# Narrow attention scores of a fused two-layer decoder: fp32 matmuls on two row quarters of the array in place of stacked and split operands

## The chip, the cores and the metric

One Trainium2 chip, all 8 of its cores. Each core runs the same program on its own 8 of the 64 batch items, with no traffic between the cores. The metric is the device time of the slowest core in microseconds (us). PE is TensorE (matmuls), DVE is VectorE, ACT is ScalarE, POOL is GpSimd, SP is SyncE, which issues the DMAs here. PSUM has 8 banks of 512 fp32 columns in each of 128 partitions.

## The reference, cut to what matters

The program is two pre-norm decoder layers: x (64 x 128 tokens x 128 channels) goes through self attention, cross attention to a context of 77 tokens, and a feed-forward part, twice. Three of the four attentions have 16 heads of 8 channels ("narrow"): the self attention of layer 0 (causal), the self attention of layer 1 (with a relative-position bias) and the cross attention of layer 1 (with a mask over the context). The fourth has heads of 64 channels ("wide").

```
# each narrow attention; H = 16 heads, D = 8 channels each
q, k, v = (split into heads of) layernorm(x) @ W + b        # k, v from the context in the cross attention
scores  = einsum('bhqd,bhkd->bhqk', q, k) * scale + bias or mask
attn    = softmax(scores)
x       = x + einsum('bhqk,bhkd->bhqd', attn, v) @ W_proj + b_proj
```

## The kernel before, in words

A core's 8 items are worked on as 4 pairs. The six phases (self0, cross0, moe, self1, cross1, columns) follow one another; `NarrowChain` runs self0 alone and self1 and cross1 as one chain of 8 pairs. Time is cut by hand into steps, and each step into four quarters r = 0 to 3. In a step three pairs are under way: `front` (normalise, transpose, project q, k and v), `middle` (scores and softmax) and `back` (values, output projection). The methods `tensor`, `scalar`, `vector`, `gpsimd` and `sync` of `NarrowChain` write each engine's queue in that fixed order, and semaphores tie the queues together; where two phases overlap, `write_quarter` deals out their parts in turn. So the order on each queue is fixed in the program, and an instruction that waits holds back all that is queued behind it on its engine.

The scores of a pair come in 4 chunks, one for each quarter: 8 heads of one item, 128 queries by 8 x 128 keys (8 x 78 in cross1), two PSUM banks of 4 heads each. How they are made in the kernel before:

- `project_qk` writes q and k of the pair (heads along the partitions, 8 channels each) to bank 0; `round_qk` (ACT, L551 and L552) adds the bias and rounds to fp32r into `hi`; `low_halves` (DVE, L619 and L622) takes the rest into `lo`.
- `stack_k` and `stack_q` (PE, L430 and L432) multiply `hi` and `lo` by the 0/1 matrices `sel`: for each group g of 4 heads, a row of 128 partitions in which every head's 8 channels stand four times (high and low halves against each other). Each of the two is 8 fp32r matmuls, into banks 2 and 3.
- `copy_k` (ACT, L578) and `copy_q` (ACT, L559) bring the stacks to SBUF, and `spread_keys` (SP, L380) copies each quarter of the key stack by DMA into the block-diagonal `k_wide`, which POOL has set to zero (`zero_keys`, L306).
- `scores` (PE): for each bank a bf16 matmul that writes the mask (L466; in self1 two fp32r ones write the bias, L463 and L464), then one fp32r matmul of 128 rows by up to 512 columns (L468).
- `find_max` (DVE, L593) and `subtract_max` (DVE, L600) work on one bank each, so four DVE instructions a chunk; the banks are 4 and 5, each filled again as soon as it is subtracted.

Behind them stand `exp_scores` (ACT, L532), eight transposes a chunk (`transpose_probs`, PE, L478), `copy_probsT` (ACT, L539), eight matmuls with values on 32-column strips of the array (`weigh_values`, PE, L494), and the sums, heads and output projection (L503, L516, L522). `transpose_heads` also waits for `copy_xnT` (ACT, L565), because both use bank 0. The first quarter of cross0 is woven into the last step of self0, and columns into the end of cross1.

## Time and profile before

| | |
|---|---|
| median of 3 runs | 449.63 us (448.97 to 450.12) |
| time of the profiled execution | 449.99 us |
| its span (first to last instruction) on the slowest core, core 4 | 448.2 us |
| spans of the 8 cores | 443.4 to 448.2 us |
| PE / DVE / ACT / POOL busy, of the span | 90% / 75% / 51% / 29% |
| self0, first scores matmul to the last chunk's | 24.7 to 89.1 us |
| self1 and cross1, the same | 287.3 to 401.6 us |

The profile is of one execution. Durations of PE matmuls are modelled to the end of the pipeline, so what two matmuls cost in a row is read from the distance of their starts; busy shares of PE say little about room that is left.

### The profile page before, as it was taken

To read this page: it belongs to the slowest core of one execution; us is meant where nothing else is said; L and a number is where in the kernel's file an instruction comes from. 1 tells how busy PE (TensorE), PEld (TensorE's weight loads), DVE (VectorE), ACT (ScalarE), POOL (GpSimd) and SP (SyncE) were. 2 spreads that over 40 slices of the span, in tenths; PEclk is the share of its full clock that TensorE was granted. 3 is DMA by queue.
4 is the path that set the end of the run, shared out by engine and by line. 5 is a ranking of instruction groups with operands and counts; after the bars stand their busy time and mean duration, and the time that the engine had idled before them with its cause. 6 is when DMAs were issued, how large, how long until landed. Compare 5 with 4: busy or idle time off the path is not lost.

```text
span 448.2 us, 9541 instructions; the slowest of 8 cores (443.4 to 448.2 us)
## 1 busy us (share of the span) xinstructions
PE 404.1 (90%) x3553; PEld 343.0 (77%) x3553; DVE 337.2 (75%) x885; ACT 230.6 (51%) x357; POOL 131.8 (29%) x198
## 2 busy tenths in 40 slices
PE   0789998989999998979999999999999999988984
PEld 0556776768798986869999999888888877865664
DVE  7469787969786877675667784788878876784875
ACT  1249774362643556262132333386676767786332
POOL 5501091012321564220256633510100111023442
PEclk9999999999999999999999999999999999999699
DMA  5512220000360000030141002022021011100001
GB/s 134 168 30 49 55 50 6 2 9 1 97 192 3 1 2 0 1 71 1 18 111 50 1 0 49 2 48 56 1 55 38 9 30 31 30 0 2 2 12 35
DMA packets 24233, 16.32 MB, mean 36 GB/s; under 512 B 8955, under 2 KB 22587, under 8 KB 23804
## 3 DMA queue, kind: packets, MB, share of 16 engines
q1 hardware_dynamic: 24188, 15.72, 14.4%
q8 instruction: 28, 0.46, 0.4%
q14 instruction: 17, 0.14, 0.1%
HBM read 9.70 MB, written 0.54 MB: 23 GB/s over the span
## 4 chain that ended last, share of the span: by engine, by line
PE 69%; DVE 14%; ACT 8%; issue 7%; DMA 2%; SPq 0%; POOLq 0%; DVEq 0%; ACTq 0%; POOL 0%
PE banks L478 8%; PE banks L1346 6%; PE banks L494 5%; PE banks L1060 3%; PE banks L1331 3%; PE banks L1332 3%; PE banks L1333 3%; PE banks L1024 3%; PE banks L468 3%; PE banks L430 3%; PE banks L432 2%; PE banks L1049 2%; PE banks L1035 2%; PE banks L1755 2%; PE banks L463 2%
## 5 line engine op out<-in xcount | busy, mean ns | idle before, releaser
L128 POOL TENSOR_TENSOR var_eps<-moments,eps_col 128x2 f32<-128x2 f32 x24 | 4.7, 196 | 165.0 <-DVE moments L123 165.0
L1391 ACT ACTIVATE moe_gate<-banks 128x512 f32<-128x512 f32 x32 | 19.1, 597 | 54.4 <-PE banks L1333 54.4
L593 DVE TENSOR_REDUCE narrow_b_row_max<-banks 128x4 f32<-128x512 f32 (+1 forms) x64 | 36.1, 581 | 12.6 <-PE banks L468 12.1
L1457 DVE TENSOR_TENSOR moe_hidden<-moe_gate,banks 128x512 f32<-128x512 f32 x32 | 21.9, 686 | 23.3 <-ACT moe_gate L1391 23.0
L539 ACT COPY narrow_b_probsT<-banks 128x1024 f32<-128x1024 f32 (+1 forms) x32 | 32.3, 1009 | 12.2 <-PE banks L478 11.7
L950 POOL TENSOR_TENSOR cross_probs<-cross_exps,cross_inv_sums 128x616 f32<-128x616 f32 x16 | 19.5, 1218 | 60.3 <-DVE cross_inv_sums L1217 60.3
L1346 PE MATMUL banks<-moe_wd,moe_hidden 128*128 128x128 f32 x256 | 34.5, 278 | 1.6 <-DVE moe_weighted L1441 1.1
L478 PE MATMUL banks<-ident,narrow_b_probs 128*128 128x128 f32 (+1 forms) x256 | 34.2, 276 | 1.7 <-ACT narrow_b_probs L532 1.2
L600 DVE TENSOR_TENSOR narrow_b_shifted<-banks,narrow_b_row_max 128x512 f32<-128x512 f32 (+1 forms) x64 | 35.4, 575 | 0.1
L1346 PEld LDWEIGHTS banks<-moe_wd,moe_hidden 128*128 128x128 f32 x256 | 31.2, 191 | 2.6 <-issue 1.8
L478 PEld LDWEIGHTS banks<-ident,narrow_b_probs 128*128 128x128 f32 (+1 forms) x256 | 28.3, 144 | 5.8 <-ACT narrow_b_probs L532 2.9
L593 DVE TENSOR_REDUCE narrow_a_row_max<-banks 128x4 f32<-128x512 f32 x32 | 21.0, 686 | 13.4 <-PE banks L468 13.3
L1116 ACT ACTIVATE cross_exps<-cross_shifted 128x616 f32<-128x616 f32 x16 | 11.5, 717 | 35.7 <-DVE cross_shifted L1184 35.7
L532 ACT ACTIVATE narrow_b_probs<-narrow_b_shifted 128x1024 f32<-128x1024 f32 (+1 forms) x32 | 28.7, 897 | 0.4 <-DVE narrow_b_shifted L600 0.4
L1178 DVE TENSOR_REDUCE cross_row_max<-banks 128x4 f32<-128x308 f32 x32 | 14.8, 475 | 13.7 <-PE banks L1024 13.5
L468 PE MATMUL banks<-narrow_b_k_wide,narrow_b_q_stack 128*128 128x512 f32 (+1 forms) x64 | 24.5, 404 | 0.0
L1129 ACT COPY cross_probsT<-banks 77x1024 f32<-77x1024 f32 x16 | 16.1, 1008 | 13.8 <-PE banks L1035 13.7
L494 PE MATMUL banks<-narrow_b_probsT,narrow_b_v 128*32 128x128 f32 (+1 forms) x512 | 20.6, 278 | 1.2 <-ACT narrow_b_probsT L539 0.8
L1331 PE MATMUL banks<-moe_xnT_hi,moe_gate_hi 128*128 128x256 f32 x64 | 20.6, 322 | 1.1 <-ACT cross_probsT L1129 1.1
L1024 PE MATMUL banks<-cross_k_wide,cross_q 128*128 128x154 f32 x128 | 21.5, 294 | 0.0
L600 DVE TENSOR_TENSOR narrow_a_shifted<-banks,narrow_a_row_max 128x512 f32<-128x512 f32 x32 | 21.0, 681 | 0.0
L539 ACT COPY narrow_a_probsT<-banks 128x1024 f32<-128x1024 f32 x16 | 16.2, 1010 | 7.8 <-PE banks L478 7.7
(307 smaller groups left out, 1254.1 us busy)
## 6 DMA issues: line engine op xcount, KB each, us to landing
narrow_a_k_wide<-narrow_a_k_stack SPq DMA_DIRECT2D x16, 128.0 KB, 2.5
narrow_b_k_wide<-narrow_b_k_stack SPq DMA_DIRECT2D x16, 128.0 KB, 2.5
narrow_b_k_wide<-narrow_b_k_stack SPq DMA_DIRECT2D x16, 78.0 KB, 2.2
moe_gate_raw<-in_moe_gate SPq DMA_DIRECT2D x1, 1024.0 KB, 6.9
moe_up_raw<-in_moe_up SPq DMA_DIRECT2D x1, 1024.0 KB, 10.5
moe_wd<-in_moe_down SPq DMA_DIRECT2D x1, 1024.0 KB, 13.7
self_natural<-bias_lines SPq DMA_DIRECT2D x1, 1024.0 KB, 6.5
x_all<-in_x SPq DMA_DIRECT2D x4, 128.0 KB, 7.8
```

Source lines behind the costliest of these rows:

```text
L468: pe.matmul(bank, self.buf.q_stack[:, p % 2, g, u * TOK:(u + 1) * TOK], self.buf.k_wide[:, p % 2, g, u, :, 0:self.KP], start=False, stop=T ...
L478: last = pe.transpose(self.banks_probsT[0:self.KL, h * TOK:(h + 1) * TOK], self.buf.probs[:, chunk % 2, h, 0:self.KL], self.core.ident[:, :])
L494: last = pe.matmul(self.bank_pv[32 * j:32 * j + 32, half * TOK:(half + 1) * TOK], self.buf.v[0:self.KL, p % 2, u, QUADS * half + j, odd, : ...
L532: act.activation(self.buf.probs[:, chunk % 2, :, 0:self.KL], self.buf.shifted[:, chunk % 2, :, 0:self.KL], ACT.Exp).then_inc(self.s.probs_ ...
L539: act.copy(self.buf.probsT[0:self.KL, chunk % 2, :], self.banks_probsT[0:self.KL, :]).then_inc(self.s.probsT_ready, 1)
L593: dve.tensor_reduce(self.buf.row_max[:, r % 2, heads], self.banks_score[:, heads, 0:self.KL], AX.X, ALU.max).then_inc(self.s.max_ready, 1)
L600: dve.tensor_tensor(self.buf.shifted[:, r % 2, heads, 0:self.KL], self.banks_score[:, heads, 0:self.KL], self.buf.row_max[:, r % 2, heads] ...
L950: pool.tensor_tensor(self.probs[:, r % 2, :, :], self.exps[:, r % 2, :, :], self.inv_sums[:, r % 2, :].unsqueeze(2).to_broadcast([TOK, 8, ...
L1024: last = pe.matmul(self.banks_score[:, 4 * b + 2 * n:4 * b + 2 * n + 2, 0:CTX], self.q[:, par, tile, u * TOK:(u + 1) * TOK], self.k_wide[: ...
L1331: pe.matmul(out, self.w_hi[which][:, tile, :], self.xnT_hi[:, m % 2, :], start=True, stop=False)
L1346: last = pe.matmul(self.bank_down[m % 2][:, at:at + C], self.hidden[:, e % 2, f, u * TOK:(u + 1) * TOK], self.wd[:, e * F_TILES + f, :], s ...
L1457: dve.tensor_tensor(self.hidden[:, e % 2, :, :], self.gate[:, e % 2, :, :], self.bank_up[e % 2].rearrange("p (f t) -> p f t", f=self.F_TILES),
```

## The change

The stacks, the halves, the selection matrices and the DMA that spreads the keys go. `copy_qk` (ACT) now writes q with its bias to SBUF in fp32, and k four times into `k_wide`: for copy j, the scale `head_rows[:, j]` and the bias `k_bias[:, j]` keep only the partitions of every fourth head and set the others to zero. `scores` multiplies 32 partitions (4 heads) of q by the same 32 of `k_wide`, in fp32, for the two groups of a chunk one after the other: partitions 0 to 31 and 32 to 63, or 64 to 95 and 96 to 127. The bias or mask matmuls (`bias_scores`) now stand ahead of both. The two banks of a chunk are taken as one: one `find_max` and one `subtract_max` for 8 heads. Even chunks use banks 4 and 5, odd ones 2 and 3; in the last pair of a chain (`lean_pairs`) all use 4 and 5, since the next phase needs 2 and 3. At the program's start, identity and weights are loaded ahead of the other inputs, and the memsets of `sel` and `k_wide` are gone.

```diff
-    def stack(self, pe, p, which, first_col, width, psum_sem):
-        for g in range(GROUPS):
-            out = self.banks_stack[:, g, 0:width]
-            pe.matmul(out, self.core.sel[:, 2 * which, g, :], self.buf.hi[:, p % 2, first_col:first_col + width],
-                      start=True, stop=False)
-            last = pe.matmul(out, self.core.sel[:, 2 * which + 1, g, :], self.buf.lo[:, p % 2, first_col:first_col + width],
-                             start=False, stop=True)
...
+    def bias_scores(self, pe, p, chunk):
+        c = (self.base + p) * 4 + chunk
...
+        wait_for(pe, self.s.shifted_ready, c if p in self.lean_pairs or (chunk == 0 and p - 1 in self.lean_pairs) else c - 1)
...
+    def scores(self, pe, p, chunks):
+        if chunks[0] == 0:
+            wait_for(pe, self.s.qk_ready, self.base + p + 1)
+        for chunk in chunks:
+            u = chunk // 2
+            for b in range(2):
+                bank, g = self.banks_of(p, chunk)[:, b * QUADS:(b + 1) * QUADS, 0:self.KP], 2 * (chunk % 2) + b
+                rows = slice(32 * g, 32 * g + 32)
+                last = pe.matmul(bank, self.buf.q[rows, p % 2, u * TOK:(u + 1) * TOK],
+                                 self.buf.k_wide[rows, p % 2, u, :, 0:self.KP], start=False, stop=True)
+            last.then_inc(self.s.score_psum, 1)
...
-    def round_qk(self, act, p):
+    def copy_qk(self, act, p):
...
+        act.activation(self.buf.q[:, p % 2, :], self.bank_front[:, 0:256], ACT.Identity, bias=self.cols[:, 0:1])
+        keys = self.bank_front[:, 256:256 + 2 * self.KP].rearrange("p (u k) -> p u k", u=2)
+        for j in range(QUADS):
+            last = act.activation(self.buf.k_wide[:, p % 2, :, j, 0:self.KP], keys, ACT.Identity,
+                                  bias=self.k_bias[:, j:j + 1], scale=self.core.head_rows[:, j:j + 1])
...
-        "units": [(narrow.q_stack_ready, 4)],
-        "scores": [(narrow.shifted_ready, 32)],
+        "units": [(narrow.shifted_ready, 12)],
+        "scores": [(narrow.shifted_ready, 16)],
...
-                    if (step, r) == (3, 3):
+                    if (step, r) == (4, 0):
                         cross0.setup_tensor(pe)
```

Three places show how the queues change. The first is PE's queue in quarter 2 of the first step with scores in self0 (`narrow_a` are the buffers of self0, `banks` is PSUM). Before:

```order
L466 MATMUL banks<-self_mask_bf,ident_bf 128x512
L468 MATMUL banks<-narrow_a_k_wide,narrow_a_q_stack 128x512
L466 MATMUL banks<-self_mask_bf,ident_bf 128x512
L468 MATMUL banks<-narrow_a_k_wide,narrow_a_q_stack 128x512
L430 MATMUL banks<-narrow_a_hi,sel 128x256
L432 MATMUL banks<-narrow_a_lo,sel 128x256
...
L478 MATMUL banks<-ident,narrow_a_probs 128x128 x8
L402 MATMUL banks<-ident,narrow_a_xn 128x128 x2
```

And with the change (L431 is the mask, L443 the scores on 32 rows, L454 the transposes of the probabilities, L384 those of the next pair's input, L470 the values):

```order
L431 MATMUL banks<-self_mask_bf,ident_bf 128x512 x2
L443 MATMUL banks<-narrow_a_k_wide,narrow_a_q 128x512 x2
L454 MATMUL banks<-ident,narrow_a_probs 128x128 x8
L384 MATMUL banks<-ident,narrow_a_xn 128x128 x2
L431 MATMUL banks<-self_mask_bf,ident_bf 128x512 x2
L443 MATMUL banks<-narrow_a_k_wide,narrow_a_q 128x512 x2
```

The eight stack matmuls that stood between the scores and the transposes are gone; the transposes follow the scores at once.

The second place is ACT's queue in quarter 2 of the third step with a front in self0, before:

```order
L545 COPY narrow_a_sumsT<-banks 128x256
L532 ACTIVATE narrow_a_probs<-narrow_a_shifted 128x1024
L539 COPY narrow_a_probsT<-banks 128x1024
L559 CAST narrow_a_q_stack<-banks 128x1024
L539 COPY narrow_a_probsT<-banks 128x1024
L565 COPY narrow_a_xnT<-banks 128x256
L532 ACTIVATE narrow_a_probs<-narrow_a_shifted 128x1024
```

and with the change:

```order
L521 COPY narrow_a_sumsT<-banks 128x256
L508 ACTIVATE narrow_a_probs<-narrow_a_shifted 128x1024
L515 COPY narrow_a_probsT<-banks 128x1024 x2
L541 COPY narrow_a_xnT<-banks 128x256
L508 ACTIVATE narrow_a_probs<-narrow_a_shifted 128x1024
```

The copy of the query stack between the two copies of transposed probabilities is gone; the exponential still stands ahead of both.

The third place is the beginning of SP's queue, the loads, before:

```order
L146 DMA x_all<-in_x 128x2x128
L281 DMA self_w<-in_self_w 128x512
L282 DMA self_cols<-in_self_cols 128x3
L283 DMA self_bo_wide<-in_self_b 128x128
L290 DMA self_mask_raw<-in_causal 128x128
L143 DMA ident<-in_identity 128x128
L146 DMA x_all<-in_x 128x2x128 x3
```

and with the change:

```order
L148 DMA x_all<-in_x 128x2x128
L144 DMA ident<-in_identity 128x128
L145 DMA head_rows<-in_head_rows 128x4
L268 DMA self_w<-in_self_w 128x512
L269 DMA self_cols<-in_self_cols 128x3
L148 DMA x_all<-in_x 128x2x128
L273 DMA self_bo_wide<-in_self_b 128x128
L280 DMA self_mask_raw<-in_causal 128x128
```

The identity moved from sixth to second place, and the mask from fifth to eighth; the second pair of x now stands ahead of the mask.

## Rows read from the trace of the kernel before

**Rows 1.** Profile page: shares of the chain that ended last

```profile
PE 69%; DVE 14%; ACT 8%; issue 7%; DMA 2%; SPq 0%; POOLq 0%; DVEq 0%; ACTq 0%; POOL 0%
```

**Rows 2.** Steady steps of self0, self1, cross1: stretch, length, busy PE, PEld, DVE, ACT

```profile
39.94:55.90 15.96, 14.91 (x154) 11.48 (x150) 12.95 (x27) 13.00 (x18) 1.57 (x3) 1.00 0.20 39
318.14:334.81 16.67, 16.66 (x157) 13.89 (x156) 14.00 (x31) 11.81 (x17) 1.59 (x3) 1.00 0.17 37
364.59:378.33 13.74, 13.11 (x153) 11.11 (x150) 10.21 (x31) 10.21 (x17) 1.59 (x3) 1.00 0.12 26
```

**Rows 3.** Timeline of the first 26 us: start, duration, engine, instruction

```profile
3.63 1.46 SPq L146 DMA_DIRECT2D x_all<-in_x x3
4.88 5.03 DVE L138 TENSOR_SCALAR narrow_a_xn<-x_all,moments,rstd 128x128 f32<-128x128 f32 x2 [1.15 <-POOL rstd L131]
6.25 3.51 POOL L306 MEMSET narrow_a_k_wide<- 128x4096 f32 x1
10.99 0.66 PE L402 MATMUL banks<-ident,narrow_a_xn 128*128 128x128 f32 x2 [10.99 <-DMA ident<-in_identity]
14.23 0.47 ACT L551 ACTIVATE narrow_a_hi<-banks,self_cols 128x256 fp32r<-128x256 f32 x1 [2.17 <-PE banks L416]
14.60 0.47 ACT L552 ACTIVATE narrow_a_hi<-banks,self_cols 128x256 fp32r<-128x256 f32 x1
24.68 0.58 PE L466 MATMUL banks<-self_mask_bf,ident_bf 128*128 128x512 bf16 x1 [2.12 <-issue]
```

**Rows 4.** DMA issues of the first 14 us: KB each, median us to landing

```profile
x_all<-in_x SPq DMA_DIRECT2D x4, 128.0 KB, 7.8
self_w<-in_self_w SPq DMA_DIRECT2D x1, 256.0 KB, 2.6
self_mask_raw<-in_causal SPq DMA_DIRECT2D x1, 64.0 KB, 7.7
ident<-in_identity SPq DMA_DIRECT2D x1, 64.0 KB, 7.7
```

**Rows 5.** Timeline of PE in self0 at full rate

```profile
60.08 0.39 PE L466 MATMUL banks<-self_mask_bf,ident_bf 128*128 128x512 bf16 x1
60.54 0.61 PE L423 MATMUL banks<-self_w,narrow_a_xnT 128*128 128x128 f32 x4
61.70 0.28 PE L430 MATMUL banks<-narrow_a_hi,sel 128*128 128x256 f32 x1
61.82 0.28 PE L432 MATMUL banks<-narrow_a_lo,sel 128*128 128x256 f32 x1
62.03 0.65 PE L494 MATMUL banks<-narrow_a_probsT,narrow_a_v 128*32 128x128 f32 x16
```

**Rows 6.** Timeline of PE elsewhere: cross0 and self1

```profile
130.25 1.09 PE L1049 MATMUL banks<-cross_probsT,cross_v 77*64 77x128 f32 x16
318.37 0.39 PE L463 MATMUL banks<-self_bias_hi,self_flip_r 128*128 128x512 f32 x1
318.61 0.39 PE L464 MATMUL banks<-self_bias_lo,self_flip_r 128*128 128x512 f32 x1
```

**Rows 7.** DVE groups by form: busy us, mean ns, idle before

```profile
L593 DVE TENSOR_REDUCE narrow_a_row_max<-banks 128x4 f32<-128x512 f32 x32 | 21.0, 686 | 13.4 <-PE banks L468 13.3
L593 DVE TENSOR_REDUCE narrow_b_row_max<-banks 128x4 f32<-128x308 f32 x32 | 14.1, 471 | 4.7 <-PE banks L468 4.3
```

**Rows 8.** Timeline of self0, quarter 2: what the transposes wait for

```profile
48.30 1.07 ACT L532 ACTIVATE narrow_a_probs<-narrow_a_shifted 128x1024 f32<-128x1024 f32 x1
49.26 1.01 ACT L539 COPY narrow_a_probsT<-banks 128x1024 f32<-128x1024 f32 x1
50.41 1.06 PE L478 MATMUL banks<-ident,narrow_a_probs 128*128 128x128 f32 x8 [0.60 <-ACT narrow_a_probsT L539]
```

**Rows 9.** Timeline of cross1, quarter 2 into 3

```profile
374.86 0.37 ACT L565 COPY narrow_b_xnT<-banks 128x256 f32<-128x256 f32 x1
375.33 0.41 PE L516 MATMUL banks<-ident,narrow_b_heads_out 128*128 128x128 f32 x2 [0.63 <-issue]
```

More of the change, by code:

```diff
@@ L200, in sb @@
             return core.sbuf(f"{name}_{what}", shape, dt, span)
-        self.k_wide = sb("k_wide", [128, 2, GROUPS, 2, QUADS, TOK], F32R, (first, last - 1))
-        self.k_stack = sb("k_stack", [128, GROUPS, 2, TOK], F32R, (4 * phase, last - 2))
+        self.k_wide = sb("k_wide", [128, 2, 2, QUADS, TOK], span=(4 * phase, last - 1))
+        self.q = sb("q", [128, 2, 2 * TOK], span=(4 * phase, last - 1))
         self.v = sb("v", [TOK, 2, 2, HEADS // 2, 2, 32], span=(first, last))
@@ L291, in setup_sync @@
                 self.loaded, 16)
-            self.loads = 4
+            self.loads = 2 if self.base == 0 else 4
     def spread_sync(self, sync):
@@ L2136, in _ @@
                     core.load_pair(sync, d["x"], 0)
+                    core.load_constants(sync, d["identity"], d["head_rows"])
+                    self0.load_weights(sync)
+                    core.load_pair(sync, d["x"], 1)
                     self0.setup_sync(sync)
-                    core.load_constants(sync, d["identity"])
-                    for pair in range(1, PAIRS):
+                    for pair in range(2, PAIRS):
                         core.load_pair(sync, d["x"], pair)
```

266 lines of the change are left out of this document (101 added, 165 removed).

## The prediction

> **What bounds the kernel now.** I read the chain that ended last first: 69% of it is PE, 14% DVE, 8% ACT [rows 1]. PE's busy share says little, as its ends are modelled, so I cut one steady step out of each narrow phase and added up what PE must do in it. A step is 15.96 us in self0, 16.67 in self1, 13.74 in cross1 [rows 2]. The prices are distances between starts: an fp32r matmul of 256 columns follows the one before by 0.12; mask plus scores of one bank cost 0.46; the four records of two fp32 matmuls of 128 columns end 0.61 after the first began, where one takes 0.28, so 0.11 a record [rows 5]. A full-width fp32 matmul thus costs two records, 0.22 at 128 columns and four times that, 0.87, at 512. A 512-column fp32r one costs 0.24 [rows 6].
>
> A self0 step on PE: scores 8 x 0.46 = 3.7; stacks 16 x 0.12 = 1.9; projection of q and k 0.87, of v 0.44; 32 transposes of probabilities x 0.11 = 3.5; values 4 x 0.44 = 1.75; the twelve other records 1.3; about seven changes between full array and strips at 0.09 (the values start 0.21 after a stack matmul that takes 0.12) [rows 5], 0.6. Sum 14.1, so nearly 2 us of the step are waits. The one the trace names: in quarter 2 the transposes waited for ACT's copy of the previous ones, which stood behind an exponential [rows 8]. In self1 the bias matmuls make the sum 15.9 of 16.67, so PE is the bound. In cross1 the sum is 12.4 of 13.74; there `transpose_heads` waited 0.63, until the copy of the next input, queued behind the query stack's copy, was out of bank 0 [rows 9]. DVE is busy 13 to 14 us of a self step [rows 2]: second, not first.
>
> The start is another matter: the first transposes wait until 10.99 for the identity, and the first mask matmul starts at 24.68 [rows 3].
>
> **The change part by part, on PE.** Removed per pair: 16 stack matmuls, 1.9 us (in cross1 the key ones are narrower but no cheaper than 0.11: 1.85). Added per chunk: two fp32 matmuls of 32 rows and 512 columns in place of two fp32r ones. What two on different row quarters cost, no row shows. The lower end is one matmul's time, 0.87; the upper is one after the other, 1.73. The nearest rows are the strips of columns: 16 fp32 records on four strips take 0.65, on two strips 1.09 [rows 5, 6], and 8 on the full array 1.06 [rows 8], that is 4, 8 and 8 turns of 0.11 and a tail: matmuls on different strips do run side by side, in fp32, with nothing lost. I take 0.87. Then 0.87 - 0.46 = +0.41; two changes of array shape, +0.19; and 0.08 for the first matmul after a change, of which I only have bounds, 0 to 0.15. That is +0.68 a chunk, 2.7 a step, against 1.9 saved: **+0.85 of PE work a self step**. In cross1 (312 columns) 0.53 - 0.28 + 0.27 = +0.52 a chunk, 2.1 a step: +0.25.
>
> The Trainium skill speaks against this side of the change: "TensorEngine Tiling (Array Packing)", Key Properties, says that going from one tiling mode to another drains the engine. By that rule, the trace agrees: the 0.09 is its size here. If changing shape cost nothing, the sum would be 48 x 0.19 = 9 us lower.
>
> **On DVE.** Two instructions of 1024 columns in place of four of 512. 686 ns at 512 and 471 at 308 columns [rows 7] give 1.05 ns a column and 0.15 fixed, so 1.22 each, 1.14 where they overlap: 0.15 less a chunk. The two `low_halves`, 0.9 a pair, go too. About 1.5 us less a self step. But the first maximum now starts only when both banks are done: from the start of a chunk to its subtraction's end 1.6 + 0.2 + 2.3 = 4.1 us, about 1 us later than now.
>
> **On ACT.** Out: two roundings, two stack copies of about 1.0. In: five activations of 256 columns, 0.37 apart and the last 0.47 [rows 3]: 1.95. Net 0.9 less. They stand in quarter 0, begin when the projection ends (2.6 into the step) and end 4.6 in; `project_v` wants them at 5.6, and copy 3 and exponential 0 come behind, done at 6.6, against transposes at 6.7. Hidden, barely; if each took 0.2 longer the step would grow by about that sum.
>
> **Steps.** In quarter 2 the stall stays and moves: exponential 1 can start 4.1 after quarter 1 began, then 0.96 to the copy and 1.0 for it [rows 8], so the transposes go at 6.1; PE gets there at 3.5 + 1.8 = 5.3. It waits 0.8 in self0, 0.4 in self1 (longer chunks), 0.3 in cross1. The stack matmuls that covered it are gone.
> - self0: 14.1 + 0.85 + 0.8, and 0.2 unnamed, about 15.95: **0** a step.
> - self1: 15.9 + 0.85 + 0.4 and 0.25 unnamed, 17.4: +0.75, four times, **+3.0**. Its first stacks lay in the end of moe, where PE is full: **-1.0** (0 to -1.9).
> - cross1: 12.4 + 0.25 + 0.3 and 0.1: 13.05, since the stack copy ahead of the input copy is gone: -0.7, three times, **-2.1**.
> - last pairs of both chains, on one pair of banks: mask and scores wait for the whole subtraction before, so a quarter is at least 4.1 (2.8 in cross1). The quarters there are longer than that today; DVE work of cross0 and columns stands in between: **+0.5** each (0 to +2), **+1.0**.
>
> **The start.** SP issues a load each 0.48: the seventh stood at 3.63, three took 1.46 [rows 3], so the first at 0.75. The identity is now the second, weights and columns fourth and fifth, issued by 2.7. The weights, near the front, landed after 2.6; later loads after 7.7 [rows 4]. I take 2.6: 5.3. The normalisation took 5.03 for two instructions while POOL's memset of `k_wide` ran [rows 3]; with the memset gone I take 0.5, ready at 5.4. From transposes to ACT 14.23 - 10.99 = 3.24: 8.6; plus 1.95: 10.6. What is late next is the second pair, whose transposes stand ahead of the first mask on PE: x issued at 3.2 and the mask at 4.1, landing after 7.8 and 7.7, at 11 and 11.9; statistics, root, normalisation and transposes bring the first mask to about 14.0. That is 24.68 - 14.0 = **-10.7**. If the early loads too took 7.7, they would land at 10.4 and the mask come at 17.3: -7.4; if all took 2.6, -12. PE then is still at the lower of its two rates (the first mask matmul takes 0.58, later ones 0.39 [rows 3, 5]), and the longer scores pay that: **+0.7**.
>
> **Sum.** -10.7 + 0.7 + 0 + 3.0 - 1.0 - 2.1 + 1.0 = -9.1; against the profiled execution's 449.99 (span 448.2 and 1.8 around it) that is 440.9; the median of the runs, 449.63, is 0.4 lower, and gives 440.5. I round to **441**.
>
> **Rivals.**
> - *The row quarters do not run side by side* (slower). The place is every scores pair, the price 0.87 more in 32 chunks and 0.53 in 16: 36 us, less about 5 of today's waits that it would hide: 441 + 31 = 472. For it: no row shows two row quarters at once. Against it: the strips of columns. It decides from 1.15 a pair upwards: 0.28 more in 32 chunks and 0.17 in 16 is 12 us, less what waits hide. Chance 0.10.
> - *They overlap in part*, as the second record of one and the first of the next: 1.30 a pair, 14 + 4 = 18, less 4 hidden: 455. Against it: the strips' sixteen records take four turns, not nine. Chance 0.09. The Trainium skill, "TensorE: Matmul & The Clock Gate", Part 3, measured 3.07 times for four row tiles of 32; at that efficiency a pair would be 1.13 here and the time some 450, an estimate that no run here shows.
> - *The start gains little*: the loads land late, or cross0 and its weights wait for something fixed in time. Then -3 instead of -10: 448. Against it: of the chain that ended last DMA has only 2% [rows 1], which is the identity's 7.7 of 448; no later step waits for a load there. Chance 0.06.
> - *The steps shrink too*, by 0.7 each in self0 and self1, if the drain and the longer chain hide in each other: 436. Chance 0.08.
>
> **How the numbers follow.** My own case has 0.67, and its range is 437 to 446. A measurement of this kernel tells about 0.3%, 1.3 us, from no change. Faster: 0.67 + 0.08 and half of the late start, 0.03: 0.78, less 0.02 for mishaps; same 0.05; slower 0.19. The range runs from 435.5 to 456: it takes in all but the serial case and a little at either end.
>
> **What would show it.** Right: the two scores matmuls of a chunk begin within some 0.02 of each other and the next matmul comes 0.9 to 1.0 later; the first mask matmul at 14; ACT's five activations in 1.95; steps of 16.0, 17.4 and 13.1; DVE less busy by some 25 us in all. Wrong: scores records 0.43 apart one by one (serial), the identity landing near 10, or in the last pairs quarters over 5.5 us.

## The result: slower by 2.8%

| | median | runs | range |
|---|---|---|---|
| before | 449.79 us | 4 | 448.97 to 450.12 |
| after | 461.87 us | 4 | 461.36 to 464.28 |

The ratio is 1.028, with a 95% interval of 1.024 to 1.032. Here and below, medians and ratios leave out the few executions in which the cores of one die ran longer than the others at a lower clock. The forecast was 441 us, faster. The sum came to -9.1 us and the measurement says +12.1, so 21 us have to be found.

### The profile page after: what moved, and what is told of

It is laid out like the page before. It is cut to its first block, busy times and chain, and to the rows that moved or that the text cites. A ratio compares the mean times of both kernels' runs of the same rounds, so it can differ in the third digit from the quotient of the medians.

```text
span 460.4 us, 9088 instructions; the slowest of 8 cores (454.6 to 460.4 us)
## 1 busy us (share of the span) xinstructions
PE 416.6 (90%) x3457; PEld 318.2 (69%) x3457; DVE 317.4 (69%) x763; ACT 225.8 (49%) x369; POOL 118.0 (26%) x194
## 4 chain that ended last, share of the span: by engine, by line
PE 70%; DVE 15%; issue 6%; ACT 6%; DMA 1%; SPq 0%; POOLq 0%; DVEq 0%; ACTq 0%; POOL 0%
PE banks L443 8%; PE banks L454 7%; PE banks L1288 6%; PE banks L470 5%; PE banks L1273 3%; PE banks L1274 3%; PE banks L1275 3%; PE banks L1002 3%; PE banks L966 3%; PE banks L431 3%; DVE narrow_b_row_max L561 2%; PE banks L991 2%; PE banks L977 2%; DVE narrow_a_row_max L561 2%; PE banks L1697 2%
## 5 line engine op out<-in xcount | busy, mean ns | idle before, releaser
L561 DVE TENSOR_REDUCE narrow_b_row_max<-banks 128x8 f32<-128x1024 f32 (+1 forms) x32 | 32.5, 1016 | 35.8 <-PE banks L443 35.8
L454 PE MATMUL banks<-ident,narrow_b_probs 128*128 128x128 f32 (+1 forms) x256 | 34.4, 277 | 2.7 <-ACT narrow_b_probs L508 1.7
L568 DVE TENSOR_TENSOR narrow_b_shifted<-banks,narrow_b_row_max 128x1024 f32<-128x1024 f32 (+1 forms) x32 | 32.4, 1013 | 3.0
L454 PEld LDWEIGHTS banks<-ident,narrow_b_probs 128*128 128x128 f32 (+1 forms) x256 | 28.0, 144 | 8.6 <-issue 5.9
L561 DVE TENSOR_REDUCE narrow_a_row_max<-banks 128x8 f32<-128x1024 f32 x16 | 19.6, 1225 | 20.6 <-PE banks L443 20.6
L443 PE MATMUL banks<-narrow_b_k_wide,narrow_b_q 32*128 32x512 f32 (+1 forms) x128 | 30.7, 556 | 0.0
L470 PE MATMUL banks<-narrow_b_probsT,narrow_b_v 128*32 128x128 f32 (+1 forms) x512 | 20.6, 278 | 5.4 <-DVE narrow_b_heads_out L579 4.6
L515 ACT COPY narrow_a_probsT<-banks 128x1024 f32<-128x1024 f32 x16 | 16.1, 1009 | 14.8 <-PE banks L454 14.8
L1071 ACT COPY cross_probsT<-banks 77x1024 f32<-77x1024 f32 x16 | 16.1, 1008 | 13.7 <-PE banks L977 13.7
L568 DVE TENSOR_TENSOR narrow_a_shifted<-banks,narrow_a_row_max 128x1024 f32<-128x1024 f32 x16 | 19.6, 1224 | 1.2
## 6 DMA issues: line engine op xcount, KB each, us to landing
moe_wd<-in_moe_down SPq DMA_DIRECT2D x1, 1024.0 KB, 12.2
```

Source lines behind the costliest of these rows:

```text
L443: last = pe.matmul(bank, self.buf.q[rows, p % 2, u * TOK:(u + 1) * TOK], self.buf.k_wide[rows, p % 2, u, :, 0:self.KP], start=False, stop= ...
L454: last = pe.transpose(self.banks_probsT[0:self.KL, h * TOK:(h + 1) * TOK], self.buf.probs[:, chunk % 2, h, 0:self.KL], self.core.ident[:, :])
L470: last = pe.matmul(self.bank_pv[32 * j:32 * j + 32, half * TOK:(half + 1) * TOK], self.buf.v[0:self.KL, p % 2, u, QUADS * half + j, odd, : ...
L515: act.copy(self.buf.probsT[0:self.KL, chunk % 2, :], self.banks_probsT[0:self.KL, :]).then_inc(self.s.probsT_ready, 1)
L561: dve.tensor_reduce(self.buf.row_max[:, chunk % 2, :], self.banks_of(p, chunk)[:, :, 0:self.KP], AX.X, ALU.max).then_inc(self.s.max_ready, 1)
L568: dve.tensor_tensor(self.buf.shifted[:, chunk % 2, :, 0:self.KL], self.banks_of(p, chunk)[:, :, 0:self.KL], self.buf.row_max[:, chunk % 2, ...
```

## The profile after

The shares of the chain that ended last hardly moved: PE 70% for 69%, DVE 15% for 14% [rows 1]. First the page's line of busy time, and that of the chain.

```profile
PE 416.6 (90%) x3457; PEld 318.2 (69%) x3457; DVE 317.4 (69%) x763; ACT 225.8 (49%) x369; POOL 118.0 (26%) x194
PE 70%; DVE 15%; issue 6%; ACT 6%; DMA 1%; SPq 0%; POOLq 0%; DVEq 0%; ACTq 0%; POOL 0%
```

The same three steady steps as in [rows 2], cut at the first scores of a pair: stretch, length, then busy PE, PEld, DVE, ACT, POOL.

```profile
33.37:50.94 17.57, 15.85 (x142) 9.32 (x141) 12.49 (x20) 12.57 (x21) 1.58 (x3) 1.00 0.00 1
323.14:342.38 19.24, 18.01 (x149) 11.39 (x148) 12.62 (x20) 11.44 (x18) 1.58 (x3) 1.00 0.03 6
375.18:389.48 14.30, 13.69 (x141) 9.19 (x141) 9.34 (x21) 9.65 (x18) 1.59 (x3) 1.00 0.00 1
```

Every step is longer: self0 by 1.6, self1 by 2.6, cross1 by 0.6. PE is busy 1.4 longer in self1's step, which leaves another 1.2 in which it waits. That wait is in quarter 0 of the step. Here is that quarter in self1, PE and DVE only: start, duration, instruction, and the idle time before it with its releaser.

```profile
323.14 1.13 PE L443 MATMUL banks<-narrow_b_k_wide,narrow_b_q 32*128 32x512 f32 x4
324.19 0.70 PE L394 MATMUL banks<-narrow_b_xnT,self_w 128*128 128x256 f32 x2
324.31 1.23 DVE L561 TENSOR_REDUCE narrow_b_row_max<-banks 128x8 f32<-128x1024 f32 x1 [1.49 <-PE banks L443]
325.16 0.38 PE L479 MATMUL banks<-ident,narrow_b_sumsT 128*128 128x128 f32 x2
325.38 1.04 PE L454 MATMUL banks<-ident,narrow_b_probs 128*128 128x128 f32 x8
325.64 1.23 DVE L568 TENSOR_TENSOR narrow_b_shifted<-banks,narrow_b_row_max 128x1024 f32<-128x1024 f32 x1
326.78 0.25 DVE L576 RECIPROCAL narrow_b_inv_sum<-banks 128x16 f32<-128x16 f32 x1
327.06 0.29 DVE L579 TENSOR_TENSOR narrow_b_heads_out<-banks,narrow_b_inv_sum 128x128 f32<-128x128 f32 x1
327.50 0.65 PE L470 MATMUL banks<-narrow_b_probsT,narrow_b_v 128*32 128x128 f32 x16 [1.08 <-DVE narrow_b_heads_out L579]
```

The transposed sums (L479) were there by 325.5. `divide_by_sums` (L576, L579), which takes them out of the bank that `weigh_values` (L470) wants to write, stands on DVE behind the whole chunk's `find_max` and `subtract_max`. It ends at 327.35, 4.2 after the scores began, and PE has waited 1.08. Before the change the divide stood behind two maxima and one subtraction of 512 columns. The maxima of a chunk also started one bank earlier, so the divide was done when PE came. The same quarter in the kernel before, whose scores start at 318.14:

```profile
318.57 1.38 DVE L593 TENSOR_REDUCE narrow_b_row_max<-banks 128x4 f32<-128x512 f32 x2 [0.25 <-PE banks L468]
320.75 0.29 DVE L611 TENSOR_TENSOR narrow_b_heads_out<-banks,narrow_b_inv_sum 128x128 f32<-128x128 f32 x1
321.19 0.64 PE L494 MATMUL banks<-narrow_b_probsT,narrow_b_v 128*32 128x128 f32 x16
```

There the divide ends 2.9 after the scores began, and the weighing (L494) follows the transposes without a wait. Over the run, the view of waits has these lines (total us, times, longest):

```profile
PE banks L470 <- DVE narrow_b_heads_out L579: 4.6, 6, 1.3
PE banks L913 <- DVE cross_xn L139: 3.0, 2, 1.8
PE banks L470 <- DVE narrow_a_heads_out L579: 2.2, 2, 1.1
```

The first and the last are this wait, 6.8 us. The second is another instruction of the same kind: cross0's first normalisation, which stands behind self0's whole-chunk maximum and holds PE for 1.8 us at the phase's start (1.0 before).

The scores themselves did what was forecast. The first rows are the view of one line, the scores in self1 (duration minimum, median and maximum in ns, first and last start):

```profile
L443 PE MATMUL banks<-narrow_b_k_wide,narrow_b_q x4: 587/640/692, 323.1 to 323.7; 32*128 32x512 f32 x4
```

Each matmul has two records. The two of the first pass start 7 ns apart, those of the second 0.53 later, and the next instruction comes 1.05 after the first (323.14 to 324.19). The row quarters do run side by side. The start came as forecast too, nearly: the transposes at 6.94 instead of 10.99, the normalisation in 0.60 instead of 5.03, the first mask matmul at 14.80 (forecast 14.0, before 24.68 [rows 3]).

```profile
4.75 0.60 DVE L139 TENSOR_SCALAR narrow_a_xn<-x_all,moments,rstd 128x128 f32<-128x128 f32 x2 [1.08 <-POOL rstd L132]
6.91 0.22 DVE L306 COPY self_bv_wide<-self_cols 128x128 f32<-128x128 f32 x1
6.94 0.66 PE L384 MATMUL banks<-ident,narrow_a_xn 128*128 128x128 f32 x2 [6.94 <-DMA self_cols<-in_self_cols]
10.18 0.47 ACT L530 ACTIVATE narrow_a_q<-banks,self_cols 128x256 f32<-128x256 f32 x1 [2.16 <-PE banks L400]
10.55 1.92 ACT L533 ACTIVATE narrow_a_k_wide<-banks,self_k_bias,head_rows 128x256 f32<-128x256 f32 x4
14.80 1.06 PE L431 MATMUL banks<-self_mask_bf,ident_bf 128*128 128x512 bf16 x2
15.80 2.08 PE L443 MATMUL banks<-narrow_a_k_wide,narrow_a_q 32*128 32x512 f32 x4
```

Following the start of each pair's first scores in both traces shows how that lead was spent: 8.9 us ahead at the first chunk, 6.6 at the second pair, 2.3 at self0's last pair, level (0.1 behind) when self1 begins, 10.0 behind when cross1 begins, 12.2 at the end.

## The experiments

Theory A: the miss is mostly that one wait, an order on DVE that wider instructions turned against PE. Theory B: it is what the row quarters cost PE. Ratios are to the kernel before, run beside it.

**The divide moved.** `vector` of the chain:

```diff
         if middle:
             middle.find_max(dve, middle_pair, r)
             yield True
-            middle.subtract_max(dve, middle_pair, r)
-            yield True
         if r % 2 == 0 and back:
             back.divide_by_sums(dve, back_pair, r // 2)
             yield True
+        if middle:
+            middle.subtract_max(dve, middle_pair, r)
+            yield True
```

> The changed kernel, with the divide by the sums (quarters 0 and 2) put between the chunk's maximum and its subtraction on VectorE instead of behind both. Theory A (the miss is mostly the wait that the weighing of chunk 2 in quarter 0 has for that divide, 1.08 us in a steady step of self1 and 0.41 in cross1): the wait goes, eight self steps give back about 1.0 each and four cross1 steps 0.4 each, so about 10 us less, near 452; the self1 step 19.2 falls to 18.2. Theory B (the miss is what the row quarters cost TensorE, 0.8 us a chunk with the changes of shape into and out of them): the next thing on TensorE is late anyway, under 3 us less, 459 to 462.

Measured: 454.98 us, ratio 1.0105 (1.0077 to 1.0133), 6.9 less than the changed kernel. That is what the waits above add up to, and less than the 10 of the forecast, which took the wait for certain in all twelve steps. The same quarter of self1:

```profile
322.41 1.13 PE L443 MATMUL banks<-narrow_b_k_wide,narrow_b_q 32*128 32x512 f32 x4
323.58 1.23 DVE L561 TENSOR_REDUCE narrow_b_row_max<-banks 128x8 f32<-128x1024 f32 x1 [1.48 <-PE banks L443]
325.14 0.29 DVE L579 TENSOR_TENSOR narrow_b_heads_out<-banks,narrow_b_inv_sum 128x128 f32<-128x128 f32 x1
325.35 1.22 DVE L568 TENSOR_TENSOR narrow_b_shifted<-banks,narrow_b_row_max 128x1024 f32<-128x1024 f32 x1
325.62 0.65 PE L470 MATMUL banks<-narrow_b_probsT,narrow_b_v 128*32 128x128 f32 x16
```

The steady steps, self0, self1, cross1:

```profile
33.52:49.94 16.42, 15.79 (x142) 9.30 (x141) 12.41 (x20) 12.48 (x21) 1.59 (x3) 1.00 0.01 1
322.41:340.50 18.09, 17.95 (x149) 11.37 (x149) 12.53 (x20) 11.54 (x18) 1.58 (x3) 1.00 0.03 6
371.50:385.32 13.82, 13.61 (x141) 9.16 (x140) 9.25 (x21) 9.65 (x18) 1.58 (x3) 1.00 0.01 1
```

The wait is gone and 1.15 of 19.24 with it, as Theory A says. What is left is Theory B's: PE is busy 17.95 of 18.09, and the step is still 1.4 above the 16.67 of before. A third of the miss is the wait; both theories hold a part.

**Width or rank.** The same place for the divide, with DVE's instructions split by bank again:

```diff
+            middle.find_max(dve, middle_pair, r, 0)
+            yield True
+            middle.find_max(dve, middle_pair, r, 1)
+            middle.subtract_max(dve, middle_pair, r, 0)
+            yield True
             back.divide_by_sums(...)
+            middle.subtract_max(dve, middle_pair, r, 1)
```

> As divide_between in order, but VectorE's maximum and subtraction are split by bank as before the change, four instructions of 512 columns: maximum 0, maximum 1, subtraction 0, divide, subtraction 1. Theory A1 (the wait came from the place of the divide in time, which width alone also shifts): the divide ends 3 x 0.69 + 0.54 = 2.6 after the first maximum starts instead of 1.75, the weighing of quarter 0 waits again, about 0.5 in self0 and self1, so 3 to 5 us above divide_between: 457 to 460. Theory A2 (only its rank behind the subtraction mattered): within 1.5 us of divide_between, 455.

Measured: 459.02 us, ratio 1.0197 (1.0166 to 1.0229), 4.0 above `divide_between`. The divide ended 3.55 after the scores began instead of 3.02, and PE waited again (2.3 us for the divide over the run, so not all of the 4.0 has this name):

```profile
323.00 0.65 PE L470 MATMUL banks<-narrow_b_probsT,narrow_b_v 128*32 128x128 f32 x16 [0.42 <-DVE narrow_b_heads_out L581]
```

So what counts is when the divide is done, with 1.23 us of work before it (`divide_between`), 1.97 here or 2.46 in the change, not its rank behind a named instruction. The kernel before had the same order as this one and no such wait there in self1, because its first maximum began while PE was still at the second bank. Wide instructions are not the fault: with the divide in the right place they are the better ones.

**Both matmuls on one row quarter:**

```diff
-                rows = slice(32 * g, 32 * g + 32)
+                rows = slice(64 * (g // 2), 64 * (g // 2) + 32)
```

> The changed kernel, with both matmuls of a chunk's scores on one and the same row quarter of the array (quarter 0 for even chunks, quarter 2 for odd ones; the scores of the second bank are then of the wrong heads). As many matmuls, as many changes of shape. If two row quarters really run side by side, the pair's 0.96 us becomes about 1.8: up to 48 times 0.85 = 41 us more, less what the waits of self0 hide, 485 to 503. If they were in turn already, no change, 462.

Measured: 506.51 us, ratio 1.126 (1.122 to 1.131), 44.6 more. The scores' line and the next instruction, to be read against 323.1 to 323.7 and 324.19 above:

```profile
L443 PE MATMUL banks<-narrow_b_k_wide,narrow_b_q x4: 587/587/692, 324.3 to 325.7; 32*128 32x512 f32 x4
```

```profile
324.33 1.98 PE L443 MATMUL banks<-narrow_b_k_wide,narrow_b_q 32*128 32x512 f32 x4
326.24 0.70 PE L394 MATMUL banks<-narrow_b_xnT,self_w 128*128 128x256 f32 x2
```

A pair in series takes 1.91, side by side 1.05: +0.86. In 32 chunks of 512 columns and 16 of 312 that is 36 us, and 44.6 came. The difference is in the cores that are compared, the slowest of each execution. Among cores whose mean granted clock lay between 0.975 and 0.985 the median span is 492.2 us here (17 cores) and 459.4 with the change (19 cores): 33 apart, so about 3 of the 36 were hidden, where the rival had taken 5. The slowest core of this profile (core 2, 502.1 us) had two things against it that core 4 (490.9 us) had not: its first four chunks took 3.78 each in place of 1.98, on core 4 only the first did, and behind 440 us its granted clock was 0.85 for 0.89. The rival "row quarters do not run side by side" is out, and its price was right for a pair and nearly right for the whole.

**One pair of banks.** The intent was every pair of the chains; the edit as run gave it to self0 and cross1 only, and self1 kept two.

```diff
-lean_pairs=(PAIRS - 1,)
+lean_pairs=tuple(range(PAIRS))
```

> The changed kernel, with every pair on one pair of score banks, as its last pairs are now. The mask or bias of a chunk then waits for the whole subtraction of the chunk before, which ends 3.75 us after that chunk's scores start in self1. With the 1.1 us of the bias a quarter of self1 can't be under 4.9 (quarters 1 and 2 are 4.2 and 3.8 now: +1.9 a step), of self0 not under 4.4 (+1.3), of cross1 not under 3.1 (+0.4): 4 x 1.9 + 3 x 1.3 + 3 x 0.4 = 13 more, about 475. If the second pair of banks is worth nothing because TensorE is full anyway, within 2 us of 462.

Measured: 471.61 us, ratio 1.047 (1.043 to 1.050), 9.7 more than the changed kernel. For self0 and cross1 alone the forecast's terms were 5, so it was too small: self0's mask waited for the subtraction seven times, 5.5 us. The missing third was then run:

> As one_pair_of_banks, whose edit reached self0 and cross1 only and left self1 on two pairs, now with self1 on one pair too. Quarters 1 and 2 of a self1 step (4.2 and 3.8) can't be under 4.9: up to 1.9 a step, four steps, 7.6 us above one_pair_of_banks, 479. If TensorE's own work hides it, under 2 us more.

Measured: 480.13 us, ratio 1.068 (1.066 to 1.070), 8.5 above `one_pair_of_banks` (forecast 7.6). The waits for the bias in self1, and for the mask in self0:

```profile
PE banks L428 <- DVE narrow_b_shifted L568: 8.4, 9, 1.6
PE banks L431 <- DVE narrow_a_shifted L568: 5.5, 7, 1.4
```

Two pairs of banks in turn are thus worth 18 us to this kernel with whole-chunk instructions on DVE (15 between cores of like clock, 0.975 to 0.985: 474.4 and 459.4). The kernel before did with one pair and instructions of one bank; that DVE's wider instructions are what needs the second pair is argued, since row quarters with one pair and instructions of one bank were not run.

**The start alone, in the kernel before:**

```diff
                     core.load_pair(sync, d["x"], 0)
+                    core.load_constants(sync, d["identity"])
+                    self0.load_weights(sync)
+                    core.load_pair(sync, d["x"], 1)
                     self0.setup_sync(sync)
...
+                        wait_for(pool, narrow.xn_ready, 1)
                         self0.zero_keys(pool, 0)
```

The bias and mask work of the setup moved behind the first projections with it.

> The kernel before with the changed kernel's start alone: identity and self0's weights ahead of the mask and the other loads, the ones on GpSimd first, the clearing of the keys only once the first tokens are normalised, and bias and mask work of the setup after the first projections. Stacks, selection matmuls and halves stay. The changed kernel began its chunk 8.9 us earlier. If that was the loads and the slow normalise (5.03 against 0.60), some 4 of the 8.9 come here too (first transposes at about 7 instead of 10.99), and stacks and keys' transfer stay: 444 to 447. If the start of the chain is hidden by what follows, no change.

Measured: 451.08 us, ratio 1.0022 (1.0007 to 1.0037): nothing gained. The early loads came as hoped (first transposes at 6.85), and then:

```profile
6.50 3.51 POOL L311 MEMSET narrow_a_k_wide<- 128x4096 f32 x1 [0.70 <-DVE narrow_a_xn L139]
```

```profile
6.74 3.35 DVE L324 COPY self_bv_wide<-self_cols 128x128 f32<-128x128 f32 x1 [0.30 <-DMA self_cols<-in_self_cols]
6.88 3.27 DVE L326 TENSOR_SCALAR self_w<-self_w 128x128 f32<-128x128 f32 x1
10.36 1.19 PE L423 MATMUL banks<-narrow_a_xnT,self_w 128*128 128x256 f32 x2 [2.84 <-DVE self_cols L327]
```

The memset of the keys no longer holds the normalisation, but the two small DVE instructions behind it, 3.3 us each in place of 0.22, and the projection waits for those. The later second memset did it again to the mask's cast (2.17 for 0.23). The Trainium skill, "Trainium Architecture — The Big Picture", What this means for kernel authors, calls the port pair of VectorE and GpSimd an exclusive lock, not a split of bandwidth. By that rule, the trace agrees: the two instructions end within 0.15 us of the memset's end at 10.01, one of them begun 0.24 behind its start. So the new order of the loads alone gives nothing while the memset and the stacks are there: the first scores start at 25.53 for 24.70. The changed kernel without the new order was not run, so what the order is worth once they are gone is not shown.

**Four row quarters.** If a shape change and a pass cost as much for two quarters as for four, two chunks should be scored together:

```diff
         elif middle:
-            middle.bias_scores(pe, middle_pair, r)
+            if r % 2 == 0:
+                middle.bias_scores(pe, middle_pair, r)
+                middle.bias_scores(pe, middle_pair, r + 1)
             yield True
-            middle.scores(pe, middle_pair, [r])
+            if r % 2 == 0:
+                middle.scores(pe, middle_pair, [r, r + 1])
```

> As divide_between, and the scores of two chunks are issued together, in quarters 0 and 2 only: bias of both chunks, then four matmuls on all four row quarters, into both pairs of banks (the last pairs of self0 and cross1 as before). Half the changes of shape, and four quarters side by side instead of two. Theory B: a step saves two visits, each at least 0.3 of changes, and up to 2 x 0.96 if four quarters take no longer than two: 0.6 to 2.5 us per step of self1 (TensorE 18.0 of 19.2 busy there), less in self0 and cross1: 4 to 20 us below divide_between. Theory A alone: no difference between the two, since TensorE is no nearer to its next wait. Rival: quarters 0 and 2 get longer and 1 and 3 shorter while VectorE keeps 2.5 us of maximum and subtraction in each, so quarter 1 waits for it: less than 4 us or slower.

Measured: 462.25 us, ratio 1.0287 (1.0249 to 1.0324), 7.3 above `divide_between`: the rival's side. But the matmuls did all that was hoped. Eight records instead of four, start to last start as before:

```profile
L443 PE MATMUL banks<-narrow_b_k_wide,narrow_b_q x8: 587/640/692, 327.1 to 327.7; 32*128 32x512 f32 x8
```

```profile
327.13 1.14 PE L443 MATMUL banks<-narrow_b_k_wide,narrow_b_q 32*128 32x512 f32 x8
328.20 0.70 PE L394 MATMUL banks<-narrow_b_xnT,self_w 128*128 128x256 f32 x2
331.72 0.71 PE L407 MATMUL banks<-self_w,narrow_b_xnT 128*128 128x128 f32 x4 [0.72 <-ACT narrow_b_k_wide L533]
```

Four quarters take 1.07 where two take 1.05. PE's busy time in the self1 step fell from 17.95 to 15.80, yet the step rose to 18.60: now PE waits for ACT and DVE, in an order of work made for chunks that come one by one.

**The order fitted to it,** first version: queries and keys projected ahead of the bias; tokens transposed and copied ahead of chunk 1's probabilities; chunk 2's probabilities last in quarter 3; cross0's first normalisation ahead of self0's maximum. The core of it, and as a control the same order with two quarters:

```diff
+        if r == 0 and front:
+            front.project_qk(pe, front_pair)
+            yield True
...
             if middle:
                 middle.weigh_values(pe, middle_pair, 1)
             if back:
                 back.project_out(pe, back_pair)
+            if middle:
+                middle.transpose_probs(pe, middle_pair, 2)
```

> As four_quarters, with the waits that its trace shows taken on by order: queries and keys of the next pair are projected ahead of the bias (the values waited 0.72 for ScalarE's copies), tokens transposed and copied ahead of the probabilities of chunk 1 (the heads' transposes waited 1.20), the probabilities of chunk 2 transposed last in quarter 3 and the copy of the transposed heads ahead of that exponential (0.38), and cross0's first normalise ahead of self0's maximum (1.84 once). TensorE is busy for 15.1 of 17.9 in a self1 step there. If the waits are independent a step loses about 2, and self1 comes to 15.7 to 16.3, below the 16.7 of the kernel before: in total 440 to 447. Rival: the steps are bound by the ring of scores, maximum, subtraction, exponential and transposes, and the waits only move: 455 to 462.

> The same new order, but scores of one chunk at a time on two row quarters, as in divide_between. Theory B: TensorE is full in self1 (18.0 of 18.1), so the order gives back only the 1.84 us at cross0's start and a little in self0: 451 to 454, and what four_quarters_reordered gains beyond that is the four quarters side by side. If the order was the gain, both give the same.

Measured: 454.24 us (ratio 1.0091, 1.0067 to 1.0114) with four quarters, 458.92 (1.0185, 1.0158 to 1.0213) with two. The order alone is worse than `divide_between` by 3.9 and helps four quarters by 8.0. In the same order four quarters are 4.7 better than two, so they do gain; but the two together are only 0.7 below `divide_between`, and the intervals overlap. Both forecasts were too hopeful. With four quarters `project_qk` now waited 0.70 in a steady step of self1 for the output's addition, and the weighing 0.65 for the divide; why the order cost two quarters 3.9 stays open.

**Second version:** bias of chunk 0, projection, bias of chunk 1; values projected ahead of the weighing; bias of chunk 2 ahead of chunk 0's transposes.

```diff
+            if r == 0:
+                middle.bias_scores(pe, middle_pair, 0)
+            if early:
+                front.project_qk(pe, front_pair)
             yield True
             if r % 2 == 0:
                 middle.bias_scores(pe, middle_pair, r + 1)
                 middle.scores(pe, middle_pair, [r, r + 1])
...
+                if not lean:
+                    middle.bias_scores(pe, middle_pair, 2)
                 middle.transpose_probs(pe, middle_pair, 0)
```

> As four_quarters_reordered, with what its trace still waits for: the projection of queries and keys waited 0.70 a step for the addition of the output, so the bias of chunk 0 goes ahead of it and that of chunk 1 behind it (in the first step of each chain it follows the scores, since there it held them up by 2 us); the weighing of chunk 2 waited 0.65 for the divide, so the values are projected ahead of it; and the bias of chunk 2 goes ahead of the transposes of chunk 0, which waited 0.27 for their exponential. If these waits are independent, 1.2 to 1.4 of the 17.8 us of a self1 step go, which comes to 16.5 (kernel before 16.7), a cross1 step from 12.4 to about 12.2 (before 13.7), and the start gives 2: 446 to 449 in total, just below the kernel before. Rival: the ring from scores to transposes of the probabilities (5.2 us in quarter 0, 5.2 in quarter 2, for 8.9 each of a half step) sets it, and the time stays at 453 to 455.

Measured: 449.59 us, ratio 1.0012 (0.9987 to 1.0037). The steady steps are now shorter than before the change (self1 16.40 for 16.67, cross1 12.47 for 13.74), but the last pairs and the first steps of the chains are longer. Two more kernels took these on. The first hunk, with the changed kernel's order in quarter 3, is for the last pairs; the other two, for a chain's first step (t is 1), are in the second kernel alone:

```diff
+        if first:
+            middle.subtract_max(dve, middle_pair, r)
...
+            if t == 1:
+                middle.exp_scores(act, middle_pair, 0)
             if front:
                 front.copy_qk(act, front_pair)
...
-        if r == 1 and front:
+        if r == (2 if t == 1 else 1) and front:
             front.project_v(pe, front_pair)
```

> As four_quarters_second_order, with the last pairs of self0 and cross1, which keep one pair of banks, given back the order of the changed kernel in quarter 3 (chunk 2 is transposed ahead of the output's projection, and its exponential runs ahead of the copy of the heads), and in cross1's last pair the subtraction ahead of the divide, since there the mask waits for the subtraction (0.51 and 0.94). self0's last pair: the values of cross0 waited 1.89 for ScalarE in its quarter 3, about 1.5 comes back; cross1's last pair 1.2 in its quarters 0 and 2. In total 2 to 3 us less, 446.5 to 448. Rival: what comes back there is waited for again in cross0 and in the last phase, no change.

> As four_quarters_last_pairs, and in the first step of each chain the exponential of chunk 0 goes ahead of the copies of queries and keys on ScalarE, and the values of the next pair are projected only after the second scores: TensorE waited 2.39 and 0.73 there, one after the other, before the bias of chunks 2 and 3. The second scores come 1.0 to 1.6 earlier in either chain: 2 to 3 us less again, 444 to 446. Rival: the next projection of queries and keys, or the values, are then what is late, and less than 1 us comes back.

Measured: 445.46 us (ratio 0.9907, 0.9880 to 0.9933) and 438.78 us (0.9771, 0.9745 to 0.9796). The last one is 2.3% faster than the kernel before and 5% faster than the change. Cores with a mean granted clock of 0.994 or more say the same: a median span of 434.2 us, against 444.7 in the kernel before. Its steady steps, to be read against [rows 2]:

```profile
33.32:48.81 15.49, 13.96 (x141) 8.80 (x140) 12.24 (x20) 12.78 (x19) 1.63 (x4) 1.00 0.01 2
311.33:327.75 16.42, 15.47 (x149) 10.81 (x148) 12.24 (x20) 11.27 (x17) 1.42 (x4) 1.00 0.03 8
355.66:368.12 12.46, 11.68 (x141) 8.76 (x140) 8.97 (x20) 9.54 (x18) 1.58 (x4) 1.00 0.01 1
```

The last edit gave 6.7 where 2 to 3 were expected. Of that, 1.8 is self1's first step (17.9 to 16.1 from first to fifth scores, on the slowest cores). Most of the rest is the clock in cross1's last pair and behind it. Each kernel's stretch of ten us there, from the view of windows (after POOL come the granted clock, the DMA share and GB/s), and its transposes of chunk 0, from the timeline; first `four_quarters_last_pairs`, then `four_quarters_first_step`, the same work.

```profile
388.00:398.00 10.00, 9.86 (x77) 7.00 (x80) 6.84 (x25) 5.68 (x10) 0.70 (x1) 0.66 0.01 2
```

```profile
389.86 1.82 PE L455 MATMUL banks<-ident,narrow_b_probs 128*77 128x128 f32 x8
```

```profile
384.00:394.00 10.00, 9.50 (x110) 6.83 (x110) 8.24 (x26) 7.23 (x13) 0.70 (x1) 1.00 0.01 2
```

```profile
386.50 1.10 PE L455 MATMUL banks<-ident,narrow_b_probs 128*77 128x128 f32 x8
```

A granted clock of 0.66 is a mix of the two levels, and at the lower one the transposes take 1.82 instead of 1.10. The runs say how much of the 6.7 this is. In those of `four_quarters_last_pairs` 18 of 40 cores had a mean granted clock under 0.975, with a median span of 443.0; in those of `four_quarters_first_step` none of 48 did. Among cores at 0.994 or more the medians are 436.0 (12 cores) and 434.2 (16): the edit's own worth is about 1.8 us, near the forecast's 2 to 3, and the other 4.9 go with the granted clock. Why PE was granted less in the one stays open.

## Why the prediction was wrong

**The step that failed** is "On DVE", with "self0: 0 a step" and "self1: +0.75" that rest on it. It saw that the first maximum starts only when both banks are done, and that the subtraction ends about 1 us later. Then it followed that only to ACT's exponential and the transposes of quarter 2. What stands behind the subtraction on DVE's own queue was not listed, and who waits for that was not asked: `divide_by_sums` in quarters 0 and 2, and behind it the weighing of chunk 2; cross0's normalisation in one place. That wait is 1.08 a step in self0 and self1, 0.41 in cross1, and at cross0 once 1.8 where it had been 1.0. Moving the divide gave back 6.9 of the 21 us. The forecast counted "1.5 us less" work for DVE as harmless good; on an engine that is second, it is the time of each result that matters and not the sum.

**The other misses are sizes,** read between the first scores of the same chunks, on the slowest core of either trace. "Measured" is after less before; the wait for the divide is still in them.

| stretch | forecast | measured | miss |
|---|---|---|---|
| start and self0's first step | -10.0 | -6.6 | 3.4 |
| self0's next two pairs, to the last one's start | 0 | +4.3 | 4.3 |
| self0's last pair to self1's start | -0.5 | +2.4 | 2.9 |
| self1 | +3.0 | +9.9 | 6.9 |
| cross1's first three pairs | -2.1 | +2.0 | 4.1 |
| the last pair and the end | +0.5 | +0.2 | -0.3 |

- *The price of a chunk on PE*: forecast +0.68, measured +0.80. The pair takes 1.05 until the next instruction starts, its change out of the row shape included (0.87 + 0.09 were taken). Going in costs 0.10, since the bias matmul ahead is followed after 0.33 instead of 0.23. The first fp32 matmul behind costs 0.11 more than the next (324.19 to 324.73 against 0.43), for the 0.08 taken. In cross1 the pair takes 0.72 to the next instruction, for 0.53 + 0.09. That 0.12 is 0.5 a step. With the divide moved, self1's step is 18.09: 0.7 above the forecast 17.4, of which this explains most; cross1's is 13.82, 0.8 above the forecast 13.05.
- *Cross1's gain was eaten.* The wait in quarter 3 that was charged to the query stack's copy fell from 0.63 [rows 9] to 0.21, but the quarter is as long as before (4.34 for 4.33), since its mask and scores now cost more. The copy of the tokens (L541) still stands behind that of the probabilities; it ends 0.91 after the quarter's first scores, before 1.23.

```profile
385.68 0.37 ACT L541 COPY narrow_b_xnT<-banks 128x256 f32<-128x256 f32 x1
386.14 0.41 PE L492 MATMUL banks<-ident,narrow_b_heads_out 128*128 128x128 f32 x2 [0.21 <-issue]
```

- *The start*: forecast -10.7, measured 24.70 to 15.80 for the first scores, -8.9. The five activations took 2.29, not 1.95 (the first is 0.37 ahead of four more that take 1.92). Self0's first step took 17.6 instead of 15.2, where the forecast had +0.7. From the first mask on PE had no gap, but took nearly twice as long for everything until 25.4 (scores of a chunk 2.08, later 1.13): these 10.6 us hold work that takes 5.7 in the next step, an estimate from the distances there. The kernel before had such a stretch too, but its first step had only 5.4 us of it, from 24.68 to 30.12. On core 0 of the changed kernel's profile, where the second chunk's scores already took 1.13, the step was 16.0. The view of windows has the granted clock of the stretch, third from the end, at 1.00, so it does not name what slowed PE.

```profile
14.80:25.40 10.60, 10.60 (x30) 5.31 (x29) 5.11 (x7) 3.71 (x8) 1.58 (x3) 1.00 0.38 128
```

- *The last pairs* took 8.8 us for quarter 0 of self0's (6.8 before), over the 5.5 that the forecast had named as its warning sign; but so was the quarter before the change, and the sign could tell nothing.

**What held.** The row quarters run side by side (7 ns between starts, forecast under 0.02), so the serial and the partly serial rival are out; `one_row_quarter` shows the serial one's price. The forecast of 0.9 to 1.0 for a pair was 1.05. The early loads, the normalisation without the memset, the first transposes, and PE as the bound of self1 were as forecast. DVE is busy 20 us less (25 forecast). The Trainium skill, "TensorE: Matmul & The Clock Gate", Part 3, gives 3.07 times for four row tiles. Here one matmul in a series costs 0.86, so four in a row and the 0.2 around them would be 3.6, an estimate, against 1.07 side by side: 3.4 times. The measurement decides: the 1.13 for a pair and the 450 us that this figure gave are not borne out, since a pair takes 1.05 with its change of shape. On the changes of shape, by the Trainium skill, "TensorEngine Tiling (Array Packing)", Key Properties, the engine drains between tiling modes. By that rule, the trace agrees: in and out it costs about 0.2 a chunk, and another 0.1 in the first matmul behind.

**What stays open.** The 21 us are not shown item by item: 6.9 is by experiment (the divide), the chunk's price and the start are by reading the trace. 48 chunks at 0.12 are 5.8 and the start is 3.4, so some 16 of the 21 have a name, an estimate that takes them as independent. Of the 4.3 in self0's pairs, the first step's 1.6 is the divide (1.08) and the chunk's price (4 x 0.12); the second's 2.7 is 1.1 more, and of the 2.9 behind it only cross0's normalisation has a name (0.8 more than before). The lower clock in `four_quarters_last_pairs` is open too. What a change of shape alone costs was read from distances in the trace and not from a run that leaves it out. And two row quarters were run as a control in the first fitted order only: how much of what came after, from 454 to 439 us, the later orders would have given them as well is not shown.

## What to carry to other kernels

When two instructions become one that is twice as wide, write down everything that is queued behind it on its own engine, and when each of these was done before and will be done now; a total that falls says nothing about them. Where matmuls use a part of the array, use the rest too: two more row quarters took 0.02 us here, and in the same order four were 4.7 us better than two (the change with two lost 2.8%, four in the last order won 2.3%). And then the order of the other engines has to be made anew, since their waits eat the gain first: 462, 454, 450, 445, 439 us are one idea in five orders, though most of the last step is the granted clock.

## What the hardware showed that was not expected

- Four fp32 matmuls of 32 rows and 512 columns on the four row quarters, into four banks, take 1.07 us; two take 1.05; two on the same quarter 1.91.
- While GpSimd clears 128x4096 in fp32 (3.51 us), small VectorE instructions of some kinds stand still and end with it: a 128x128 copy took 3.35 for 0.22, a scaling 3.27 for 0.22, two normalisations 5.03 for 0.60. Moving the memset only chose which of them.
- The slowest core of eight is often the one that was granted less clock: two kernels that differ by 6.7 us there differ by 1.8 between cores at 0.994 or more.
- A start that is 4 us earlier in its loads (transposes at 6.85 for 10.99) gave no time at all while that memset and the stacks stood behind it.
